# Both blocks of the gated linear attention taken through each stage together, with four PSUM banks and buffers each, 32-row level matmuls, and inverse roots by log and exp

## The diff under test

Every array of the GLA exists twice, the second block's in the area that later holds the first slot of keys, so the first load of keys now waits until both blocks' outputs are out. Block b has PSUM banks 4b to 4b+3. Every engine's program has loops over the two blocks inside each stage, where it had one loop over blocks around all stages. The spread of the queries is gone: the scores of a level are made by sixteen matmuls with 32 rows and 64 columns (one per chunk and head) where there were four with 128 rows and 256 columns. One bank set per block holds all levels, so a level's matmuls wait for the select of the level before. The value and gate projection comes after the gates. The inverse roots of the GLA's norm and of the first two layer norms are exp(-0.5 ln x) on ScalarE, where they were a power on GpSimd.

```diff
...
+        def gla_work(slot):
+            carve = arena(slot)
+            return ([carve(TB) for _ in range(7)] + [carve(2, TB // 2) for _ in range(3)] + [carve(2, TB)])
+        q_t, k_t, pre, suf, z1, z2, zm, ek, eq, q_l, k_l = zip(gla_work(slot1), gla_work(slot0))
...
+        a_sc = [carve(GH * NC, P) for _ in range(NB)]
...
             sp.wait_ge(s("mask_out"), 48)
-            sp.wait_ge(s("ctx_used"), 1)
+            sp.wait_ge(s("o_ps"), NB)
             key_rows(0)
             load_keys(0, 0, s("keys_in0"))
...
+            for lv in range(LEVELS):
+                for b in range(NB):
                     m = 1 << lv
-                    pv = pre[:, :].rearrange("p (n two m) -> p n two m", two=2, m=m)
-                    sv = suf[:, :].rearrange("p (n two m) -> p n two m", two=2, m=m)
-                    pool.wait_ge(s("lvl_exp"), b * LEVELS + lv + 1)
+                    n = lv * NB + b
+                    pv = pre[b].rearrange("p (n two m) -> p n two m", two=2, m=m)
+                    sv = suf[b].rearrange("p (n two m) -> p n two m", two=2, m=m)
+                    pool.wait_ge(s("lvl_exp"), n + 1)
                     link(pool.tensor_tensor(sv[:, :, 0, :], sv[:, :, 0, :],
                                             rep(pv[:, :, 1, m - 1], 2, m), ALU.add))
                     pool.tensor_tensor(pv[:, :, 1, :], pv[:, :, 1, :],
                                        rep(pv[:, :, 0, m - 1], 2, m), ALU.add).then_inc(s("lvl_upd"), 1)
...
+            def rsqrt(b, n, width):
+                act.wait_ge(s("rs_in"), n)
+                link(act.activation(rs[:, b, 1, 0:width], rs[:, b, 0, 0:width], ACT.Ln))
+                act.activation(rs[:, b, 1, 0:width], rs[:, b, 1, 0:width], ACT.Exp, scale=-0.5)\
+                   .then_inc(s("rs_out"), 1)
...
-                def spread(lv):
-                    n = b * LEVELS + lv
-                    act.wait_ge(s("lvl_kq"), n + 1)
-                    if n >= 2:
-                        act.wait_ge(s("lvl_ps"), n - 1)
-                    for h in range(GH):
-                        r = slice(DK * h, DK * h + DK)
-                        ins = act.activation(qx[r, lv % 2, h, :], q_l[r, lv % 2, :], ACT.Copy)
-                    ins.then_inc(s("lvl_qx"), 1)
...
-                act.activation(dec[:, :], pre[:, P - 1:TB:P], ACT.Exp, scale=1.0 / 16)\
+                act.activation(gw[b], ps[:, 4 * b:4 * b + 4, 256:512], ACT.Tanh, scale=0.5)
+                act.activation(v_g[b], ps[:, 4 * b:4 * b + 4, 0:256], ACT.Copy).then_inc(s("v_sb"), 1)
+            act.preload_act_table_set("natural_log_exp_and_others")
...
+            for lv in range(LEVELS):
+                for b in range(NB):
+                    decays(b, lv)
+            for b in range(NB):
...
-                act.activation(sq, ps[:, 4:8, 0:256], ACT.Square).then_inc(s("o_sq"), 1)
+                act.activation(sq[b], ps[:, 4 * b + 2:4 * b + 4, :].rearrange("p a (c n) -> p (a c) n", c=2), ACT.Square)\
+                   .then_inc(s("o_sq"), 1)
+            for b in range(NB):
+                rsqrt(b, b + 1, GH * NC)
...
-                def select(lv):
-                    m = 1 << lv
-                    dve.wait_ge(s("lvl_ps"), b * LEVELS + lv + 1)
-                    bank = 2 * (lv % 2)
-                    tgt = a_sc.rearrange("p k (n two m) -> p k n two m", two=2, m=m)[:, :, :, 1, :]
-                    src = ps[:, bank:bank + 2, :].rearrange("p b (k n m) -> p (b k) n m", n=P // 2 // m, m=m)
-                    msk = rep(lmask[:, lv, 0:P // 2].bitcast(U16), 1, NC * GH)\
-                        .rearrange("p k (n m) -> p k n m", m=m)
-                    link(dve.copy_predicated(tgt, msk, src))
...
+            def select(b, lv):
+                m = 1 << lv
+                dve.wait_ge(s("lvl_ps"), lv * NB + b + 1)
+                tgt = a_sc[b].rearrange("p k (n two m) -> p k n two m", two=2, m=m)[:, :, :, 1, :]
+                src = ps[:, 4 * b:4 * b + 4, :]\
+                    .rearrange("p h (c l n m) -> p (h c) l n m", c=NC, l=2, m=m)[:, :, 0]
+                msk = rep(lmask[:, lv, 0:P // 2].bitcast(U16), 1, NC * GH)\
+                    .rearrange("p k (n m) -> p k n m", m=m)
+                link(dve.copy_predicated(tgt, msk, src))
+                dve.sem_inc(s("a_sel"), 1)
+            decayed(0, 0)
+            diagonal(0)
+            decayed(1, 0)
+            diagonal(1)
+            for b in range(NB):
+                decayed(b, 1)
+            for lv in range(LEVELS):
+                for b in range(NB):
+                    select(b, lv)
                     if lv + 2 < LEVELS:
-                        decayed(lv + 2)
-                    if lv == 0:
-                        dve.wait_ge(s("v_sb"), b + 1)
-                        dve.scalar_tensor_tensor(gw, gw, 1.0, ps[:, 4:8, 256:512], ALU.add, ALU.mult)\
-                           .then_inc(s("vg_free"), 1)
+                        decayed(b, lv + 2)
...
                 dve.sem_inc(s("og"), 1)
+            for b in range(NB):
                 dve.wait_ge(s("wo_ps"), b + 1)
-                link(dve.tensor_tensor(ln_r[:, :, :], ps[:, 2, :].rearrange("p (c d) -> p c d", c=NC),
+                link(dve.tensor_tensor(ln_r[:, b, :, :], ps[:, 4 * b + 2, :].rearrange("p (c d) -> p c d", c=NC),
                                        xtok[:, NC * b:NC * b + NC, :], ALU.add))
-                layer_norm(b, 2 * b + 2, "x1_ready")
+                norm_stats(b)
+                norm_root(b)
+            for b in range(NB):
+                norm_apply(b, NB + b + 1, "x1_ready")
+            for b in range(NB):
                 dve.wait_ge(s("q2_ps"), b + 1)
-                if b:
-                    dve.wait_ge(s("q_out"), 16 * b)
...
-                dve.sem_inc(s("q_sq"), 1)
+                link(dve.tensor_scalar(q2[b], ps[:, 4 * b, :], xb[:, 0:1], float(DH) ** -0.5 * LOG2,
+                                       ALU.add, ALU.mult))
+                dve.tensor_tensor(qsq[b], q2[b], q2[b], ALU.mult).then_inc(s("q_sq"), 1)
+                split3(lambda i: qp[b][:, i, :], q2[b], q2r[b], "q_parts")
+            for i in range(KP):
+                dve.wait_ge(s(f"k_out{i}"), 16 * len(range(i, NG, KP)))
+            for b in range(NB):
                 dve.wait_ge(s("qn_ps"), b + 1)
-                dve.tensor_scalar(bound[:, :], ps[0:XH, 2, :], dist[:, NG:NG + 1], 1e-20, ALU.mult, ALU.add)\
-                   .then_inc(s("bound_sq"), 1)
-                if b + 1 < NB:
-                    block_start(b + 1)
+                dve.tensor_scalar(bound[:, b, :], ps[0:XH, 4 * b + 1, :], dist[:, NG:NG + 1], 1e-20, ALU.mult, ALU.add)\
+                    .then_inc(s("bound_sq"), 1)
+            for b in range(NB):
                 dve.wait_ge(s("bound"), b + 1)
-                if b == 0:
-                    for i in range(KP):
-                        dve.wait_ge(s(f"k_out{i}"), 16 * len(range(i, NG, KP)))
-                link(dve.tensor_reduce(bmax[:, :], bound[:, :], AX.X, ALU.max))
-                link(dve.tensor_scalar(viol[0:XH, 2 + b:3 + b], bmax[:, :], BOUND_MAX, 0.0, ALU.is_le, ALU.is_equal))
-                if b == NB - 1:
-                    dve.sem_inc(s("viol"), 1)
-                    dve.wait_ge(s("viol_ps"), 1)
-                    link(dve.tensor_reduce(vsum[:, :], ps[0:1, 1, 0:4], AX.X, ALU.add))
-                    dve.tensor_scalar(flag[:, :], vsum[:, :], 0.0, None, ALU.is_gt).then_inc(s("flag"), 1)
-                link(dve.tensor_scalar(mneg[:, b, :], bound[:, :], -LOG2, -BOUND_MAX * LOG2, ALU.mult, ALU.max))
+                link(dve.tensor_scalar(mneg[:, b, :], bound[:, b, :], -LOG2, -BOUND_MAX * LOG2, ALU.mult, ALU.max))
                 if b:
                     dve.wait_ge(s("m_out"), 16 * b)
                 split3(lambda i: mp[:, i, :], mneg[:, b, :], mneg[:, 2, :], "m_parts")
-            dve.sem_inc(s("slot1_free"), 1)
+                link(dve.tensor_reduce(bmax[:, :], bound[:, b, :], AX.X, ALU.max))
+                link(dve.tensor_scalar(viol[0:XH, 2 + b:3 + b], bmax[:, :], BOUND_MAX, 0.0, ALU.is_le, ALU.is_equal))
+            dve.sem_inc(s("viol"), 1)
+            dve.wait_ge(s("viol_ps"), 1)
...
+                    ins = mm(ps[:, 4 * b + c, :], xT[:, TB * b + P * c:TB * b + P * c + P],
+                             wvg[:, :, :].rearrange("p a n -> p (a n)"), start=True, stop=True)
+                ins.then_inc(s("vg_ps"), 1)
+            def heads_scores(b, keys, queries, width):
+                for c in range(NC):
+                    for h in range(GH):
+                        r = slice(DK * h, DK * h + DK)
+                        ins = mm(ps[:, 4 * b + h, P * c:P * c + width], keys[r, P * c:P * c + P],
+                                 queries[r, width * c:width * c + width], start=True, stop=True)
+                return ins
+            for b in range(NB):
+                pe.wait_ge(s("vg_free"), b + 1)
```

(146 more changed lines are left out.)

248 lines of the change are left out of this document (98 added, 150 removed).

## What the kernel has to compute

```python
# x: 1024 x 128; ctx: 6404 x 128
def _L0_attn_ref(x, ...):                      # gated linear attention, 4 heads, DK 32, DV 64
    q = heads(x @ Wq, DK) * scale
    k = heads(x @ Wk, DK)
    v = heads(x @ Wv, DV)
    gk = heads(jax.nn.log_sigmoid(x @ gk_w1 @ gk_w2 + gk_b2) / GATE_NORM, DK)
    # S = S * exp(g_t) + k_t v_t;  o_t = q_t S, over 1024 steps
    o = _gla_scan(q, k, v, gk)
    rms = o * jax.lax.rsqrt(jnp.mean(o * o, axis=-1, keepdims=True) + EPS)
    o = rms * g_norm_w * (g * jax.nn.sigmoid(g))
    return o.reshape(B, L, VALUE_DIM) @ Wo

x = _layernorm(x + _L0_attn_ref(x, ...))
x = _layernorm(x + _L0_xattn_ref(x, ctx, ctx, mask, ...))   # 16 heads of 8, 6404 keys
x = _layernorm(x + _L0_ffn_ref(x, ...))                     # 16 experts, 4 chosen
```

## The kernel as it stood

| | |
|---|---|
| Time, median of 3 runs | 1031.09 us (1030.63 to 1033.13) |
| Profiled execution: time, span | 1032.72 us, 1030.6 us |
| Busy, share of the span | PE 85%, DVE 80%, ACT 75%, POOL 7% |
| Granted clock, mean of the execution | 0.929 of full |
| First block of GLA, on the chain that ended last | 62.5 to 149.4 us |
| Second block of GLA, to the flag that lets the cross attention start | 149.4 to 239.6 us |
| of it: projections and gate | 149.4 to 159.6 |
| diagonal and seven levels | 159.6 to 196.2 |
| state and output | 196.2 to 209.1 |
| squares, root, gating, transposes, Wo | 209.1 to 222.9 |
| layer norm, transposes, query projection | 222.9 to 231.4 |
| query split, bound, flag | 231.4 to 239.6 |
| First exponential of the cross attention | 244.9 us |
| DMA rate, mean over the slice 51.5 to 77.3 us | 113 GB/s |

### Its profile

The page is one execution under the profiler, slowest core; times in us unless marked ns, Lnnn a source line. Parts: engine busy times, 40 slices in busy tenths (PEclk is TensorE's granted clock), DMA queues, the critical chain, the costliest instruction groups (busy, mean ns, idle before and its releaser), DMA issues.

```text
span 1030.6 us, 14503 instructions
## 1 busy us (share of the span) xinstructions
PE 880.5 (85%) x5769; PEld 252.6 (25%) x5769; DVE 820.4 (80%) x972; ACT 775.5 (75%) x910; POOL 76.4 (7%) x81
## 2 busy tenths in 40 slices
PE   5766556745999999999999999999999999998796
PEld 3424423530111111111111111111111111114453
DVE  5666447533998899799799989979979997998676
ACT  2336116215999999999999999999999999993211
POOL 3753113110000000000000000000000000000000
PEclk9987758666999999999999999999999999999799
DMA  7243011004300500410240040031024002000000
GB/s 272 99 113 94 0 32 21 1 0 88 98 1 13 81 6 1 69 31 2 34 66 1 10 87 3 1 62 37 1 32 67 1 1 79 2 1 1 1 1 21
DMA packets 20571, 39.44 MB, mean 38 GB/s; under 512 B 3158, under 2 KB 17624, under 8 KB 18824
## 3 DMA queue, kind: packets, MB, share of 16 engines
q1 hardware_dynamic: 20500, 38.48, 17.1%
HBM read 32.01 MB, written 6.46 MB: 37 GB/s over the span
## 4 chain that ended last, share of the span: by engine, by line
DVE 46%; PE 25%; ACT 15%; issue 8%; POOL 3%; DMA 3%; SPq 0%; POOLq 0%; DVEq 0%; ACTq 0%
ACT prob L559 13%; DVE shared L863 8%; PE ps L1186 8%; DVE epoly L871 5%; DVE epoly L873 5%; DVE epoly L872 5%; PE ps L1174 5%; DVE epoly L870 5%; DVE state L866 3%; DVE shared L867 3%; PE ps L1044 2%; DMA k_dram<-shared 2%; DVE shared L849 2%; DVE prob L725 1%; POOL rs L425 1%
## 5 line engine op out<-in xcount | busy, mean ns | idle before, releaser
L559 ACT ACTIVATE prob<-ps 128x1024 f32<-128x1024 f32 x736 | 686.2, 1043 | 13.3 <-PE ps L1174 12.0
L1186 PE MATMUL ps<-prob,vaug 128*9 128x512 f32 x2944 | 385.7, 596 | 0.0
L1174 PE MATMUL ps<-qaug,kbuf 64*128 64x512 bf16 x1632 | 286.0, 387 | 34.4 <-DVE shared L863 12.2
L1174 PEld LDWEIGHTS ps<-qaug,kbuf 64*128 64x128 bf16 x1632 | 67.1, 93 | 448.7 <-ACT prob L559 385.0
L863 DVE TENSOR_SCALAR shared<-ps 128x1024 int32<-128x1024 f32 x80 | 97.9, 1224 | 15.7 <-PE ps L1174 13.3
L873 DVE SCALAR_TENSOR_TENSOR epoly<-epoly,shared 128x1024 f32<-128x1024 f32 x80 | 98.0, 1225 | 2.8
L871 DVE SCALAR_TENSOR_TENSOR epoly<-epoly,state 128x1024 f32<-128x1024 f32 x80 | 98.0, 1225 | 2.7
L872 DVE SCALAR_TENSOR_TENSOR epoly<-epoly,state 128x1024 f32<-128x1024 f32 x80 | 98.0, 1225 | 2.7
L870 DVE SCALAR_TENSOR_TENSOR epoly<-state 128x1024 f32<-128x1024 f32 x80 | 97.5, 1219 | 0.0
L1186 PEld LDWEIGHTS ps<-prob,vaug 128*9 128x9 f32 x2944 | 43.8, 88 | 116.5 <-issue 96.8
L1044 PE MATMUL ps<-osb,kbuf 128*128 128x256 f32 x112 | 40.6, 532 | 24.3 <-ACT osb L516 21.6
(11 more groups left out here) (193 smaller groups left out, 606.2 us busy)
## 6 DMA issues: line engine op xcount, KB each, us to landing
kbuf<-k_dram SPq DMA_DIRECT2D x96, 204.0 KB
k_dram<-shared SPq DMA_DIRECT2D x17, 288.0 KB, 2.3
qaug<-q_dram SPq DMA_DIRECT2D x24, 64.0 KB
kbuf<-in_c_krows SPq DMA_DIRECT2D x8, 165.8 KB
kbuf<-in_ctxT SPq DMA_DIRECT2D x1, 960.0 KB, 8.0
kbuf<-in_ctxT SPq DMA_DIRECT2D x1, 898.0 KB, 9.8
kbuf<-in_ctxT SPq DMA_DIRECT2D x1, 768.0 KB, 7.2
q_dram<-qp SPq DMA_DIRECT2D x2, 384.0 KB, 2.5
```

What stands on the lines that cost most here:

```text
L559: act.activation(prob[:, i % RING, 2 * a:2 * a + 2, :], ps[:, 2 * (n % 3):2 * (n % 3) + 2, :], ACT.Exp, scale=1.0 / LOG2).then_inc(s("act_ ...
L1174: ins = mm(ps[:, 2 * (n % 3) + i, :], kbuf[half(i), u % 2, a, t * P:t * P + P], qaug[half(i), 2 * u + a, :], start=True, stop=True)
L1186: ins = mm(ps[32 * h:32 * h + DH + 1, 6 + u % 2, :], vaug[:, t, u % NHG * HG + h, :], mine, start=first, stop=last, skip_group_check=True)
```

## Measured

The kernel takes 993.18 us (median of four runs, 991.92 to 993.71); in the same comparison the kernel before took 1032.11 us. That is 38.9 us less.

What follows compares the result with a forecast made beforehand. Waiting bounds the stretch until 239.6 us, and the other block's work fills it; VectorE then bounds the levels. Stages sum to 138 us where 177 stood, 39 less; about 1 gained, perhaps 3 taken back: 994 us, range 982 to 1007.

Steps and rivals of the forecast that it cites:

- VectorE would bound the levels: Diagonals and levels of both blocks: selects 22.4 us, scaling, diagonals and gaps about 23, together 45 us at VectorE's rate.
- the 32-row matmuls: In the levels, sixteen matmuls of 64 columns were to take at most 1.2 us per level.
- the removed spread: In the levels, TensorE idled 12.4 us behind the query spread copies (11.5 us of ScalarE), which the change removes.
- Squares to Wo: Stage after state and output, both blocks: 16.5 us where 28 stood, shorter also by GpSimd's power.
- GpSimd's power: Inverse roots on GpSimd; dropping them was to shorten squares to Wo, with no size of its own.
- a lower TensorE clock: Set-aside: together with GpSimd colliding with VectorE it was to take back perhaps 3 us.
- projections and gates: Start of GLA, both blocks: projections, gates and the now exposed value projection, 25 us.
- state and output: Stage after the levels, both blocks: bound by TensorE, 23 us where 26 stood.
- Split, bound, flag: Stage before the cross attention: 18 us, longer than the exposed 13.5, since both blocks' splits stand ahead of the flag.
- the keys should just fit: First keys before the cross attention: loading needs some 30 us, about 45 are available.
- The second layer norm: Merging the second layer norm of both blocks was to give about 1 us.
- The five stages up to the query projection: Projections and gates 25 us, diagonals and levels 45, state and output 23, squares to Wo 16.5, layer norm and query projection 10.5.

## Looking back

### Why the prediction was right

**The main cause is the overlap of the two blocks.** With levels and roots left as they were, and only both blocks taken through each stage together, the kernel took 990.1 us (ratio to the kernel before 0.959, interval 0.956 to 0.962); the whole change took 993.2 us (0.961, 0.958 to 0.965). The other two parts save 8.6 us (32-row levels without the spread) and 6.9 us (roots on ScalarE) while the blocks run one after the other, 19.3 us together, and nothing measurable once they overlap: with the old levels put back the changed kernel took 991.3 us, with GpSimd's roots 994.4 us. They shorten waits that the other block's work already fills. The shares thus depend on the order: after both small parts the overlap adds only 19 to 21 us, but the overlap alone reaches the whole gain and the small parts alone reach half. The forecast was 994 us.

**What bounds the stretch.** The forecast said that waiting bounds it, and that VectorE would bound the levels once they overlap. This held: before, VectorE worked 44 of 69 us in diagonals and levels, and the fourteen selects stood behind 21.3 us of waiting; after, it works 43.9 of 47.9 us, and the fourteen wait 1.4 us. The levels were to take 45 us and took 47.9. The Trainium skill, in "TensorEngine Tiling (Array Packing)", section PSUM Bottleneck, warns that packing speeds up TensorE but not the evacuation of PSUM. The trace agrees: the selects, which read PSUM, took 1596 ns each, before and after.

**Where a term was mis-sized: the 32-row matmuls.** The forecast took at most 1.2 us for the sixteen matmuls of a level, from sixteen of 128 columns that took 1.2 us. They took 1.98 us. In the whole stretch of the levels the granted clock was 0.50, the 1.2 GHz level, while the same levels with 128-row matmuls of 256 columns were granted 0.86. The clock is what the forecast missed: in the kernel with both small parts and the blocks in series, one level's sixteen took 1.15 us where the granted clock was 1.00, and 2.02 us where it was 0.50. It cost nothing here because VectorE was slower still: the stretch took 47.9 us, and 47.8 us with the wide form at 0.86. The forecast also counted the removed spread among the gains. With the blocks one after the other it was right to: 32-row levels without the spread shortened the two blocks' levels from 67.5 to 52.0 us, of which 8.6 us were left in the kernel's time. Leaving the spread in costs nothing in the overlapped kernel.

**Squares to Wo: 10.2 us, forecast 16.5.** The forecast gives this stage as one number, so which of its parts was too long stays open; these are the measured ones. Both blocks' transposes stand together now (3.3 us on the chain, 2.0 us per block before). The Wo projections took 1.9 us per block with the granted clock at 1.00, and only 1.84 us of them is on the chain; before, each came behind a wait and took 3.8 us at a granted clock of 0.50. The five profiled kernels with both blocks together took 10.2 to 10.4 us here. The forecast credited GpSimd's power with a part of the saving; with the power left on GpSimd the same stretch took 10.3 us.

**The clock elsewhere.** The forecast set time aside for a lower TensorE clock. Outside the levels it was higher with both blocks together: 0.89 in the projections and gates (0.67 and 0.82 in the two blocks before), 0.83 in state and output (0.73 and 0.74). These two stages took 21.9 and 19.4 us where 25 and 23 were forecast. How much of that is the clock was not separated.

**Split, bound, flag: 31.8 us to the first exponential, forecast 23.3.** The forecast said that the keys should just fit. Their own arrival was not what the cross attention waited for; but the query parts' transfer to DRAM, a round trip that everything behind it needs, took 8.9 us behind them, and VectorE stood 8.35 us waiting for the first block's maxima to leave. With 16 columns of the first keys in place of all, the transfer took about 2.6 us, this stage 25.7 us, and the kernel 986.9 us: the late keys cost about 6 us (6.1 in the trace; 6.3 by the medians, 4 by the ratios). The other 7 us over the 18.8 us before (25.7 against 18.8) are in the merged order, where the flag, and the second block's query parts, come behind the first block's maxima and their round trip; this was seen in the chain and not tested alone.

**The second layer norm: forecast 1 us, worth nothing.** From VectorE's last reciprocal to the transposes for the experts the chain takes 3.7 us less (10.9 against 14.6 us), but the transposes and routing products of both blocks, which the first block's had done early before, now stand on it: 7.5 us against 4.0. In the profiled run another 2.9 us went to a clock of 0.78 at the start of the experts, where before it was 1.00; the kernel with the overlap alone and the one with GpSimd's roots were granted 1.00 from 925 to 940 us, so this is no mark of the overlap.

**How the errors met.** The five stages up to the query projection took 109.0 us where 120.0 were forecast, the last one 31.8 where 23.3 were. What follows grew by 2.9 us where 2 were forecast (1 us gained, 3 us set aside for clock and collisions). So the span fell by 38.7 us where 37 were forecast: the total is closer than its parts by luck, since errors of 11 and 8.5 us went against each other. That the time fell was safe, because the saving comes from work standing side by side, which the trace before showed as idle time: VectorE stood idle in nearly half of the two blocks.

### What to carry to other kernels

Two independent chains of short steps that run one after the other are first put side by side, stage by stage; what shortens single steps (a cheaper matmul form, a root on a faster engine) is measured after that, because overlap hides it. Gains measured in the serial form are not added to that of the overlap: 8.6 and 6.9 us alone, nothing measurable on top of it. Nor does a small total say that the part did little: cheaper levels that save 15.5 us in their own stretch saved 8.6 us in the kernel. Read the stretch as well as the total. When buffers are doubled by borrowing the room of a later load, look at what else shares the load's queue: here a transfer of 384 KB with a round trip behind it took 8.9 us after 3.3 MB of keys and their rows, and 2.6 us after 0.8 MB.

### What the runs showed of the hardware

- Sixteen matmuls with 32 rows and 64 columns took 1.98 us at a granted clock of 0.50 and, in a serial kernel, 1.15 us at 1.00; the four 128-row, 256-column ones that they replace took 1.99 us at the faster level. The clock of 0.50 stayed for the whole 47.9 us of the levels, with TensorE busy 28.0 us of them; with 128-row matmuls TensorE was busy 33.1 us of 47.8 and was granted 0.86.
- VectorE's product of two SBUF operands (L709) took 0.41 us at its shortest and 2.56 us while GpSimd ran its multiplication of the gates; it ended 0.3 us after it, as two rows of the timeline of the kernel after show:

```profile
116.22 4.91 POOL L451 TENSOR_TENSOR prob<-prob,gnw 128x1024 f32<-128x1024 f32 x2
...
118.84 2.56 DVE L709 TENSOR_TENSOR kbuf<-kbuf 128x256 f32<-128x256 f32 x1
```

  The Trainium skill, in "GPSIMD Engine Reference", section Specifications, says that GpSimd shares its SBUF interface with VectorE, with contention for VectorE instructions that have two SBUF inputs; the trace agrees. The kernel before had the same 2.56 us in its second block, so it is no cost of the change.

- The power on GpSimd took 2.90 us for 128x16 and 1.01 us for 128x4 elements; logarithm and exponential on ScalarE took 0.21 us each, for either size.
